# A weight split moved behind a plan, and attention scores taken as queries by keys

## The diff under test

The third early split of VectorE goes from the last routing iteration to the place behind the plan, with the three that are there already. In the second attention the turned rows become the stationary operand and the keys the moving one: each tile has its own four matmuls of 120 columns (a matmul of these types is two passes in the trace), scores come out as queries by keys and need no transposes. The scale, now negative, is folded into the keys and their bias ahead. The bias is spread over all partitions once: VectorE writes diagonal matrices, a matmul with ones sums them, ScalarE copies the result. VectorE then adds the bias and finds the extreme of each row in one operation for each tile. One of VectorE's two copies of turned rows goes to ScalarE, which no longer moves the scores.

```diff
@@ routing, VectorE, one iteration
                 if route:
                     gate_best(p, 1, logits_at[1])
-                if not attend:
-                    expert_lo(DVE_LO[2])
                 if route:
                     logits_at[2] = gate_logits(s, p, 2)
...
             plan()
-            for e in DVE_LO[3:]:
+            for e in DVE_LO[2:]:
                 expert_lo(e)
@@ second attention, SyncE
+            sp.wait_ge(S["bias_summed"], TILES)
             for b in range(BATCHES):
                 if b + AHEAD < BATCHES:
                     load_x(b + AHEAD)
@@ TensorE
             def score(j):
...
-                for c in range(CHUNKS):
-                    last = pe.matmul(score_bank[0:KEYS, :], keys[:, j % 2, c, :], x_t[:, c, :], start=c == 0,
-                                     stop=c == CHUNKS - 1)
-                last.then_inc(S["scored"], 1)
-
-            def turn_scores(j):
-                pe.wait_ge(S["scores_ready"], j + 1)
-                wait(pe, S["weighed"], TILES * j)
                 for i in range(TILES):
-                    last = pe.transpose(score_turns[:, i, 0:KEYS], scores[0:KEYS, i * P:(i + 1) * P],
-                                        consts["ident"][0:KEYS, 0:KEYS])
-                last.then_inc(S["scores_turned"], 1)
+                    copied(pe, j, i)
+                    for c in range(CHUNKS):
+                        last = pe.matmul(score_banks[:, j % 2, i, 0:KEYS], x_t[:, c, i * P:(i + 1) * P], keys[:, j % 2, c, :],
+                                         start=c == 0, stop=c == CHUNKS - 1)
+                    last.then_inc(S["scored"], 1)
+
+            def spread_bias(g):
+
+                pe.wait_ge(S["bias_diagonal"], g + 1)
+                wait(pe, S["bias_kept"], g - BANKS + 1)
+                pe.matmul(sums[:, g % BANKS, 0:TILES * KEYS], ones[0:KEYS, :], diagonal(g).rearrange("p b k -> p (b k)"),
+                          start=True, stop=True).then_inc(S["bias_summed"], 1)
...
+            pe.wait_ge(S["ones_made"], 1)
+            for g in range(BANKS):
+                spread_bias(g)
             for i in range(TILES):
                 turn_x(0, i)
+            spread_bias(BANKS)
@@ ScalarE
-                if here:
-                    wait(act, S["scores_turned"], j)
-                    act.wait_ge(S["scored"], j + 1)
-                    act.activation(scores[0:KEYS, :], score_bank[0:KEYS, :], ACT.Identity,
-                                   bias=key_bias[0:KEYS, j:j + 1], scale=D ** -0.5).then_inc(S["scores_ready"], 1)
                 if ahead:
                     copy_x(j + 1, 0)
...
-                        act.activation(probs[:, i, :], score_turns[:, i, 0:KEYS], ACT.Exp, bias=minus_peak[:, i:i + 1],
+                        act.wait_ge(S["peaked"], TILES * j + i + 1)
+                        act.activation(probs[:, i, :], scores[:, i, :], ACT.Exp, bias=minus_peak[:, i:i + 1], scale=-1.0,
                                        accum_out=total[:, i:i + 1]).then_inc(S["weighed"], 1)
                 if ahead:
                     copy_x(j + 1, 2)
+                    copy_x(j + 1, 3)
@@ VectorE
+            for g in range(TILES):
+                dve.tensor_tensor(diagonal(g), consts["ident"][0:KEYS, 0:KEYS].unsqueeze(1).broadcast_to([KEYS, TILES, KEYS]),
+                                  key_bias[0:KEYS, TILES * g:TILES * (g + 1)].unsqueeze(2).broadcast_to([KEYS, TILES, KEYS]),
+                                  ALU.mult).then_inc(S["bias_diagonal"], 1)
             copy_x(0, 1)
-            copy_x(0, 3)
+            dve.wait_ge(S["bias_kept"], TILES)
...
-                    dve.wait_ge(S["scores_turned"], j + 1)
-                    dve.tensor_reduce(minus_peak[:], score_turns[:, :, 0:KEYS], AX_X, ALU.max, negate=True
-                                      ).then_inc(S["peaked"], 1)
+                    wait(dve, S["weighed"], TILES * j)
+                    dve.wait_ge(S["scored"], TILES * (j + 1))
+                    for i in range(TILES):
+                        dve.tensor_tensor_reduce(scores[:, i, :], score_banks[:, j % 2, i, 0:KEYS], bias_rows[:, j, :], 1.0, FAR,
+                                                 ALU.add, ALU.min, accum_out=minus_peak[:, i:i + 1]).then_inc(S["peaked"], 1)
...
-                if ahead:
-                    copy_x(j + 1, 3)
```

More of the change, by code:

```diff
@@ L125, in later_state @@
     return {"keys": mem.sbuf("context_keys", [P, 2, CHUNKS, KEYS]), "values": mem.sbuf("context_values", [P, 2, 2, D], F32R),
-            "bias_row": mem.sbuf("quantized_bias_row", [P, D]), "sems": S,
+            "bias_row": mem.sbuf("quantized_bias_row", [P, D]), "ones": mem.sbuf("context_ones", [P, P]), "sems": S,
             "x3": nc.alloc_sbuf_tensor_at("x3", [P, BATCHES * TILES, RESULT], F32,
@@ L467, in _ @@
                 act.activation(fold_t[:, :, m % 2, :], fold_bank[:, 0:WIDE].rearrange("p (b k) -> p b k", k=KEYS), ACT.Identity,
-                               bias=w1_cols[:, m:m + 1]).then_inc(fold_copied, 1)
+                               bias=w1_cols[:, m:m + 1], scale=-D ** -0.5).then_inc(fold_copied, 1)
                 if s == TURN_TERNARY:
@@ L521, in _ @@
                 wait(dve, w1_summed, c)
-                dve.scalar_tensor_tensor(product[:], raw[W1][:, c, :], 1.0, b1_row[:], ALU.mult, ALU.mult,
+                dve.scalar_tensor_tensor(product[:], raw[W1][:, c, :], -D ** -0.5, b1_row[:], ALU.mult, ALU.mult,
                                          accum_out=w1_cols[:, c:c + 1]).then_inc(w1_summed, 1)
@@ L545, in _ @@
                 dve.wait_ge(k1_ready, s + 1)
-                dve.scalar_tensor_tensor(product[0:KEYS], k1[0:KEYS], D ** -0.5, b1_row[0:KEYS], ALU.mult, ALU.mult,
+                dve.scalar_tensor_tensor(product[0:KEYS], k1[0:KEYS], -D ** -0.5, b1_row[0:KEYS], ALU.mult, ALU.mult,
                                          accum_out=keep["key_bias"][0:KEYS, s:s + 1]).then_inc(bias_ready, 1)
@@ L1618, in attend_context @@
         key_bias = keep["key_bias"]
-        scores = mem.sbuf("scores", [P, SEQ])
+        scores, bias_rows, ones = mem.sbuf("scores", [P, TILES, KEYS]), mem.sbuf("bias_rows", [P, BATCHES, KEYS]), later["ones"]
         minus_peak = mem.sbuf("minus_peak", [P, TILES])
@@ L1627, in attend_context @@
             "row_sum", "minus_mean", "square_sum", "spread")]
-        score_bank, score_turns, prob_turns = mem.psum("score_bank", [P, SEQ]), mem.psum("score_turns", [P, TILES, P]), \
-            mem.psum("prob_turns", [P, TILES, P])
+        score_banks, prob_turns = mem.psum("score_banks", [P, 2, TILES, P]), mem.psum("prob_turns", [P, TILES, P])
         turns, sums = mem.psum("turns", [P, 2, CHUNKS, P]), mem.psum("sums", [P, BANKS, D])
         S = {n: mem.sem(n) for n in (
-            "xn_ready", "turned", "copied_act", "copied_dve", "scored", "scores_ready", "scores_turned",
+            "xn_ready", "turned", "copied_act", "copied_dve", "scored", "ones_made", "bias_diagonal", "bias_summed", "bias_kept",
             "peaked", "weighed", "probs_turned", "probs_hi", "probs_lo", "inverted", "gain_made", "attended", "mixed",
@@ L1643, in row, with copied, diagonal @@
             return x3[:, n, 0:D]
-        def copied(i):
-            return S["copied_dve"] if i % 2 else S["copied_act"]
+        ON_ACT = (0, 2, 3)
+        def copied(eng, b, i):
+            if i in ON_ACT:
+                wait(eng, S["copied_act"], len(ON_ACT) * b + ON_ACT.index(i) + 1)
+            else:
+                wait(eng, S["copied_dve"], b + 1)
+        def diagonal(g):
+            return x3[0:KEYS, TILES * (BATCHES - 1) + g, 0:TILES * KEYS].rearrange("p (b k) -> p b k", k=KEYS)
         def batch(b):
@@ L1663, in load_keys @@
             def load_keys(b):
-                wait(sp, S["scored"], b - 1)
+                wait(sp, S["scored"], TILES * (b - 1))
                 sp.dma_start(keys[:, b % 2], t["fold_keys"][b]).then_inc(keys_loaded[b % 2], 16)
-                wait(sp, S["scores_ready"], b - 1)
             def load_values(b):
@@ L1719, in scale_of @@
                                    ALU.mult).then_inc(S["offset3_made"], 1)
+            pool.memset(ones[:], 1.0).then_inc(S["ones_made"], 1)
             normalize(0)
@@ L1736, in turn_x @@
                 pe.wait_ge(S["xn_ready"], TILES * b + i + 1)
-                wait(pe, copied(i), 2 * b + i // 2)
+                if TILES * b + i >= 2:
+                    copied(pe, b - (i < 2), (i + 2) % TILES)
                 for c in range(CHUNKS):
@@ L1742, in score @@
             def score(j):
-                pe.wait_ge(S["copied_act"], 2 * (j + 1))
-                pe.wait_ge(S["copied_dve"], 2 * (j + 1))
                 pe.wait_ge(keys_loaded[j % 2], 16 * (j // 2 + 1))
-                wait(pe, S["scores_ready"], j)
-                for c in range(CHUNKS):
-                    last = pe.matmul(score_bank[0:KEYS, :], keys[:, j % 2, c, :], x_t[:, c, :], start=c == 0,
-                                     stop=c == CHUNKS - 1)
```

(38 more changed lines are left out.)

## What the kernel has to compute

```python
x = x + tanh(g_xattn[0]) * _L0_xattn_ref(_layernorm(x), ctx_1024, ...)   # 16 heads
x = x + tanh(g_ffn[0]) * _L0_ffn_ref(_layernorm(x), ...)                 # each row goes to one of 8 experts
x = x + tanh(g_xattn[1]) * _L1_xattn_ref(_layernorm(x), ctx_1024, ctx_1024, Wq, bq)
x = x + tanh(g_ffn[1]) * _L1_ffn_ref(_layernorm(x), weight, bias)        # quantized

def _L0_ffn_ref(x, Wg, bg, We, be):
    probs = softmax(x @ Wg + bg, axis=-1)
    idx = argmax(probs, axis=-1)                                         # e_idx = idx % 8
    ...
def _L1_xattn_ref(query, key, value, Wq, bq):
    q, k, v = query @ Wq + bq, key @ Wq + bq, value @ Wq + bq
    weights = softmax(einsum('bqd,bkd->bqk', q, k) / sqrt(512), axis=-1)
    return einsum('bqk,bkd->bqd', weights, v)
```

## Baseline

| what | value |
| --- | --- |
| median of 3 runs | 1517.36 us (1513.44 to 1519.09) |
| the profiled execution's own time | 1520.71 us |
| span of the profile | 1518.6 us |
| TensorE (PE) busy over the span | 1411.5 us, 93% |
| VectorE (DVE) busy over the span | 1073.7 us, 71% |
| ScalarE (ACT) busy over the span | 775.7 us, 51% |
| GpSimd (POOL) busy over the span | 652.6 us, 43% |
| in 1300 to 1400 us (second attention): PE, DVE, ACT busy | 100.00, 90.75, 75.25 us |
| in 1000 to 1010 us (between routing and experts): PE busy | 0.00 us |

### One profiled run, no edit

One profiled execution on the slowest core, in us unless ns is written; L12 is line 12 of the kernel. 1 busy time (PEld: TensorE's weight loads), 2 busy tenths in 40 slices (PEclk: granted clock), 3 DMA queues, 4 the chain that ended last, 5 costly groups with the idle time before them and its releaser, 6 DMA issues. The chain is left out here.

```text
span 1518.6 us, 26251 instructions
## 1 busy us (share of the span) xinstructions
PE 1411.5 (93%) x7479; PEld 1041.3 (69%) x7490; DVE 1073.7 (71%) x2237; ACT 775.7 (51%) x1711; POOL 652.6 (43%) x991
## 2 busy tenths in 40 slices
PE   7999978999999999999999998739999986999598
PEld 5888765777676777777777775528887764766465
DVE  5586645666776666676666776568888872899798
ACT  4321124555565555565555555435555542777654
POOL 0022232453344543435533443615555653554586
PEclk9999987999999999999999999869999997999899
DMA  6889861122112121112121023368888876764155
GB/s 212 240 280 302 277 193 39 42 76 69 46 45 75 68 75 54 35 67 71 72 75 47 34 75 112 139 207 229 241 243 246 231 226 208 213 193 119 39 198 208
DMA packets 105781, 213.41 MB, mean 141 GB/s; under 512 B 9776, under 2 KB 24112, under 8 KB 105712
## 3 DMA queue, kind: packets, MB, share of 16 engines
q1 hardware_dynamic: 94336, 175.90, 37.6%
q0 software_dynamic: 10800, 35.60, 6.0%
q10 hardware_dynamic: 576, 1.06, 0.2%
HBM read 132.34 MB, written 80.19 MB: 140 GB/s over the span
## 5 line engine op out<-in xcount | busy, mean ns | idle before, releaser
L961 ACT ACTIVATE attend_weights<-attend_score,attend_shift 120x512 f32<-120x512 f32 x256 | 172.7, 692 | 68.7 <-DVE attend_shift L1099 68.7
L1344 POOL TENSOR_SCALAR attend_minus_mean<-attend_row_sum 128x1 f32<-128x1 f32 x64 | 14.2, 222 | 335.7 <-DVE attend_x L1184 335.5
L1099 DVE TENSOR_REDUCE attend_shift<-attend_score 120x4 f32<-120x2048 f32 x64 | 146.0, 2282 | 3.0 <-PE attend_score L837 3.0
L1071 DVE TENSOR_TENSOR attend_x_t_lo<-attend_turns,attend_x_t_hi 128x512 fp32r<-128x512 f32 x128 | 86.6, 688 | 73.2 <-ACT attend_x_t_hi L943 73.2
L943 ACT ACTIVATE attend_x_t_hi<-attend_turns 128x512 fp32r<-128x512 f32 x128 | 74.6, 600 | 98.1 <-PE attend_turns L800 98.0
L135 PE MATMUL experts_sums<-expert_w,experts_x_t_lo 128*128 x284 | 118.8, 418 | 0.3 <-DVE experts_x_t_lo L1503 0.3
L137 PE MATMUL experts_sums<-expert_w,experts_x_t_hi 128*128 x284 | 112.6, 396 | 0.0
L136 PE MATMUL experts_sums<-expert_w,experts_x_t_hi 128*128 x284 | 112.4, 396 | 0.0
L135 PE MATMUL attend_sums<-wo_hi,attend_out_t_lo 128*128 128x512 f32 x256 | 103.9, 406 | 6.0 <-DVE attend_out_t_lo L1092 6.0
L135 PE MATMUL attend_sums<-wg_hi,attend_x_t_lo 128*128 128x512 f32 x256 | 106.0, 414 | 3.6 <-DVE attend_x_t_lo L1071 3.6
L135 PE MATMUL attend_sums<-attend_x_t_hi,wq_lo 128*128 128x512 f32 x256 | 107.0, 418 | 1.4 <-DVE attend_x_t_lo L1071 1.4
(11 more groups left out here) (280 smaller groups left out, 3933.7 us busy)
## 6 DMA issues: line engine op xcount, KB each, us to landing
experts_x<-routed SPq DMA_DIRECT2D x71, 258.0 KB, 3.9
experts_bias<-in_L_ffn_be SPq DMA_DIRECT2D x71, 256.0 KB, 4.4
attend_x<-in_x SPq DMA_DIRECT2D x16, 1024.0 KB, 5.6
out_x<-x SPq DMA_DIRECT2D x32, 512.0 KB, 2.8
x<-results SPq DMA_DIRECT2D x15, 1028.0 KB, 7.4
raw<-in_x SPq DMA_DIRECT2D x8, 1024.0 KB, 8.4
prepare_raw<-in_x SPq DMA_DIRECT2D x8, 1024.0 KB, 8.3
expert_raw<-in_L_ffn_We SPq DMA_DIRECT2D x8, 1024.0 KB, 7.5
```

Of the source, the lines that this page charges most:

```text
L961: act.activation(weights[0:KEYS, m % 2, g, :], score[0:KEYS, g, :], ACT.Exp, bias=shift[0:KEYS, m % 2, g:g + 1], accum_out=total[0:KEYS, m ...
L1071: dve.tensor_tensor(lo, turns[:, bank], hi.bitcast(F32), ALU.subtract).then_inc(S["turn_done"], 1)
L1099: dve.tensor_reduce(shift[0:KEYS, m % 2, :], score[0:KEYS], AX_X, ALU.max, negate=True).then_inc(S["shifted"], 1)
L1344: pool.tensor_scalar(minus_mean1[:, i:i + 1], row_sum1[:, i:i + 1], -1.0 / D, None, ALU.mult).then_inc(S["mean1_made"], 1)
```

## Timing with the edit

Run time went down by 0.66%.

The changed kernel takes 1507.51 us (median of 5 runs, 1504.69 to 1510.01) against 1517.36 us (1513.44 to 1522.09): a ratio of 0.9934, 95% interval 0.9907 to 0.9960, so 10.0 us less (6.1 to 14.1). Forecast were 1507.5 us and 10 us less. By the traces, though, the two parts of that sum were each off, in opposite directions.

The account below looks back on a forecast made before the run. VectorE was taken to bound the end of routing (-6.9 us) and TensorE, without a gap, the second attention (-3 us): total -10 us, 1507.5 us, range 1500 to 1519.

Parts of the forecast that it names:

- the two parts of that sum: End of routing, third early split moved: -6.9 us; second attention, new form of the scores: -3 us.
- the first part: End of routing: the third split ends only when GpSimd's two end and delays the last best-gate operation; moving it, -6.9 us.
- the 6.9 us that the prediction gave to moving the split: End of routing: best-gate operation starts at 983.4 instead of 990.24, scatter at 988.0; all that follows 6.9 us earlier.
- what follows the scatter moves with it: After routing: padding rows, scatters, expert loads and the first expert tile each come 6.9 us earlier.
- the prediction's rival: Second attention: each small pass waits 0.18 us for its weight load; +30 us in 16 batches, 1540 us; slower overall 0.11.
- the steady gain of a batch: Second attention: four score transposes go, 0.44 us; half taken as kept, 0.2 us in 16 batches: -3 us.
- The prediction's two small terms: Second attention: shorter chain in first and last batches, about -2 us; bias matmuls and copies, mostly under a wait, +2 us.

## Afterwards

### Why the prediction was right, and where its terms were not

The measured outcome, 10.0 us less (6.1 to 14.1), has two causes that add up. Moving the split alone gave 4.9 us (2.3 to 7.4), the attention's new form alone 3.2 us (1.2 to 5.3), together 8.1 us. The larger by these medians, though the intervals overlap, is the split: in the last routing iteration VectorE's subtraction, which makes the low part of one expert's weights, stood still until GpSimd's two subtractions of the same kind had ended, and with it the last gates, the scatter and the start of the experts.

Right: the place and the mechanism of the first part. The prediction said that the 9.13 us of the third split came from GpSimd's splits and held up the last best-gate operation. With GpSimd's two moved behind its scatter instead, that split took 2.29 us in its old place. With them in the way it ended 2.16 us after GpSimd's last one in each of three kernels, whether it had started 7.0 or 5.5 us before that end. In the Trainium skill, "SBUF — State Buffer", section "SBUF: two separate sides", a port pair shared by VectorE and GpSimd is an exclusive lock, taken also by a VectorE operation with two inputs in SBUF against a GpSimd operation that reads SBUF, and the loser blocks fully; these traces agree. VectorE's split, with both inputs in SBUF, stood until GpSimd's were done, while the best-gate operation, one input in PSUM, took its usual 0.69 us at 983.08 in the changed kernel, with GpSimd's splits running from 978.84 to 988.03. By that section the lock is held for one whole instruction; here VectorE came during the first of GpSimd's two operations and stood through both.

Wrong in a detail: the prediction had the split end when GpSimd's splits end, at 986.7. It ended at 988.85, after a run of its own of 2.16 us behind them.

Mis-sized: the 6.9 us that the prediction gave to moving the split. That was the distance from the end of the gate sums, TensorE's matmuls for the last gates (983.3), to VectorE's best-gate operation (990.24) in one trace. The step that was left out is that GpSimd's splits hold VectorE in the new order too. In the changed kernel VectorE's small operation that makes expert numbers of the best gates (128x4) came while GpSimd still ran; it took 0.59 us instead of 0.17 and ended as GpSimd's splits ended (988.07 and 988.03), and so it did with the split alone moved (990.14 and 990.10). In these traces the scatter thus follows GpSimd's end in both orders: 8.19, 8.18 and 8.18 us behind it in three kernels with the old order, 2.93 us in both with the new. The gain is 5.3 us. Gate sums that come earlier would hardly add to it, as an estimate from these rows: with GpSimd's end at 986.7 as before, the scatter would come at 989.6, where the prediction had 988.0. How early the gate sums come differed between traces with the granted clock: from 970 to 976 us it was 0.83 in the kernel before and 0.50 in the changed one, and the last gate matmul came 5.35 and 6.50 us after the start of GpSimd's splits.

Right: that what follows the scatter moves with it. From scatter to first expert matmul it was 18.5 us before, 18.2 after the change and 18.3 with the split alone moved; in the changed kernel the splits behind the plan were done 5.5 us before that matmul (1003.7 and 1009.18).

Right: that in the second attention a batch's scores as 32 small passes cost about what 8 long ones do. They took 3.57 us against 3.43, where 3.5 had been forecast; the prediction's rival, each pass behind its own weight load of 0.18 us, would have made 5.9 us. The Trainium skill, "TensorE: Matmul & The Clock Gate", section "The mechanism", says that weight loads overlap running matmuls only when the row groups differ. By the formula of its section "LDWEIGHTS (loading the stationary operand)" 128 columns load in 107 ns, so that, as an estimate from that page and the 100 ns that 120 columns take at the spacing of the 512-column passes, 32 passes one after another would take 6.6 us. The trace has 0.112 us from pass to pass with loads of the full 128 rows, so the measurement decides against that sentence here; it fits what the same section of the Trainium skill says of loads into a background weight buffer, which are pulled ahead of running matmuls.

Mis-sized, on the low side: the steady gain of a batch. The prediction kept half of the 0.44 us of the four score transposes, 0.2 us. In the trace the transposes took 0.41 us, the scores cost 0.14 us more, and a batch became 0.25 us shorter, 8.82 to 8.57 us, with TensorE gapless in both; the first and the last batch became 0.6 and 0.5 us shorter. From the first to the last batch that makes 4.4 us by the traces, where the prediction had 3. The runs, 3.2 us (1.2 to 5.3), allow both.

The prediction's two small terms, 2 us off for shorter chains and 2 us on for the bias work, roughly cancel at the start: from the last expert matmul to the first batch's turned probabilities it is 27.1 and 27.9 us with the new attention, and 27.6 and 27.9 us with the old one where its first scores ran at the higher clock. Where they ran at the lower clock it is 30.5 and 30.3 us. The first scores were fast in all three traces with matmuls in front of the first transposes, as the bias matmuls of the change are, and in one of three without; whether a part of the attention's gain comes from there is not shown.

That the sum came out within a microsecond was in part luck: by the traces the first part was taken too large (6.9 for 5.3) and the second too small (3 for 4.4). By the runs alone, 4.9 us (2.3 to 7.4) and 3.2 us (1.2 to 5.3), neither term can be told from the measured one.

### What to carry over

When an elementwise operation on one engine takes four times what its neighbours take, look at what the other elementwise engine does in the same microseconds, and whether the long record ends a fixed time after that engine's work does; then move one of the two to where nothing waits. A gain is measured from the event that really released the old work: an anchor that does not release it (here the gate sums), taken from a single trace, moves with the clock. Swapping the stationary and the moving operand to save a transpose pays only if the smaller passes, each with a weight load of its own, cost less than what is saved: here 0.14 us more against 0.41 us saved. The spacing of transposes of nearly the same size in the old trace told that ahead.

### What the hardware showed unexpectedly

The record of a blocked VectorE operation includes its wait: 9.13, 7.71 and 7.63 us for the same split in three kernels, depending only on how long GpSimd still had to run, against 2.29 us with GpSimd out of the way. It waited for both of GpSimd's operations, though it had come during the first. With GpSimd's splits placed behind the scatter, in the way of VectorE's last ones, both lose: one of VectorE's splits took 6.58 us, and GpSimd's took 5.70 and 6.55 us instead of 4.66 and 4.53. There VectorE's third split also came during GpSimd's first (at 995.71, in 994.45 to 1000.14), but it ended at 1002.29, 2.15 us after that first one, and GpSimd's second one, begun at 1000.10, lasted until 1006.65. So VectorE was let in between the two there; why it was not in the other three is not shown.

The granted clock at the start of the second attention differed between executions that did the same work: in the kernel before, after 14.6 us of idle TensorE, the first scores took 6.08 us (clock 0.50 from 1265 to 1270 us); with the split alone moved, which leaves TensorE's program there as it was, they took 3.66 us after 14.5 us (clock 1.00 from 1263.1 to 1266.8 us). A single trace must not be asked what such a stretch costs.
